# A selective-scan stage inside a vision tower: convolution moved to TensorE, drives in two banks, more exponents on GpSimd, calls reordered

## The chip, the cores and the metric

One Trainium2 chip (trn2), the program on all 8 of its cores, each with 4 of the 32 images. Time is device microseconds of the slowest core.

## The reference, cut to what matters

A vision tower: patch embedding, three attention blocks with feed-forward or mixture layers, then a stack of 16 Mamba layers, then one more mixture layer. The change touches only the stack of 16 layers. One layer, for a sequence of 36 tokens an image, with 192 channels, 384 inner channels, 16 states:

```python
def mamba_layer(x, p):
    h = rmsnorm(x, nw)
    u, z = jnp.split(jnp.einsum('blh,ch->blc', h, in_w), 2, axis=-1)
    u = jax.nn.silu(causal_conv(u, cw, cb))       # 4 taps along the tokens, each channel by itself
    proj = jnp.einsum('bli,ci->blc', u, xp_w)     # -> dt_r (48), Bm (16), Cm (16)
    dt = jax.nn.softplus(jnp.einsum('blr,ir->bli', dt_r, dtw) + dtb)
    A = -jnp.exp(a_log)
    # per token t: h = exp(dt_t * A) * h + (dt_t * u_t) * B_t ; y_t = sum_n h * C_t
    y = selective_scan(u, dt, A, Bm, Cm, dp)      # + u * D
    y = y * jax.nn.silu(z)
    return x + jnp.einsum('bli,hi->blh', y, ow)
```

## The kernel before

A core holds 4 images, 144 token columns. The Mamba stage (`l3_mamba`) cuts them into two groups of 2 images (W = 72 columns) that don't depend on each other, and runs 32 steps, layer by layer and group by group. Channels lie on partitions: 192 as 2 chunks of 96, the 384 inner channels as JC = 3 chunks of 128, so that an inner activation is a tile 128 x 216. The 16 states go in 8 units of 2, so that a unit is 128 x 432.

A step does the following. `square`, `mean`, `root` make the norm's factor; `u_proj` and `z_proj` project on TensorE (TensorE = PE; VectorE = DVE; ScalarE = ACT; GpSimd = POOL); `scale_u` (L1518) applies the factor. `taps` (L1534 and L1530) is the convolution, on VectorE: for each chunk one multiply with the bias and three multiply-adds, 12 instructions of 66 to 72 columns, into PSUM. `clip_u`, `exp_u` (three activations) and `silu_u` (L1572) follow, and the same for z. `low_proj` and `dt_proj` (L1597, L1619) with `exp_dt`, `series_dt`, `soften` (L1674 to L1688) make dt; `dt_u` (L1695) makes dt times u. `bc_proj` and `split` (L1628, L1640 to L1649) make the B and C rows in three bf16 parts, and `fill_d` and `fill_a` (L1701) spread them over all partitions into PSUM: B rows into a ring of two banks that VectorE reads, C rows into one bank that ScalarE copies to SBUF (`copy_rows`, L1735).

Then, for each unit: `drive_dve` (L1795) writes dt u B into one PSUM bank, `scan` (L1828) runs the recurrence over it, `read_pool` (L1815) multiplies by C on GpSimd, and `sum_y` (L1852) adds the states up on TensorE with an identity. The factors exp(dt A) come from ScalarE: for units 0 to 3 by one activation for each state and chunk (`decays`, L1751), for units 4 to 7 by a product on GpSimd (`exponents`, L1764) and one wide activation (`unit_decays`, L1776). `skip_y` (L1841) adds u D by diagonal weights, `gate` (L1864) multiplies by silu(z), `out_proj` (L1875) projects, `add_out` (L1883) adds to the residual. The next step of the same group, two steps on, needs that sum.

An fp32 matmul in the code is two records in the trace, a bf16 one is one.

What sets the order: each engine executes a list of calls written out by hand, one loop over the steps for each engine, with calls of neighbouring steps interleaved, and semaphores between them. The weights of a layer are loaded by SyncE into one of SLOTS = 3 slots, a new one as soon as both steps of the layer three before it are added; ScalarE then folds the norm's weights into the projection (`fold_norm`, L1467) at every second step. The drive has one bank, so that

```python
if s or unit:
    dve.wait_ge(sem["scanned"], UNITS * s + unit)
```

makes each drive wait for the scan in front of it.

## Time and profile before

| | us |
|---|---|
| median of 3 runs | 1029.02 (1026.67 to 1034.53) |
| the profiled execution | 1030.13 |
| its span, slowest core (core 0) | 1028.4 |
| spans of the eight cores | 1015.5 to 1028.4 |
| first and last `add_out` of the Mamba stage | 312.6 and 992.6 |

The span is the time from the first to the last instruction of a core. A row of a timeline that stands for several instructions gives the time that they cover together; neighbouring instructions of one engine overlap at their ends, so that the distance of two starts is what one costs in a dense stretch. The granted clock of TensorE is a share of full speed, 1.00 being 2.4 GHz and 0.50 being 1.2 GHz.

### The profile page before, as it was taken

To read this page: it belongs to the slowest core of one execution; us is meant where nothing else is said; L and a number is where in the kernel's file an instruction comes from. 1 tells how busy PE (TensorE), PEld (TensorE's weight loads), DVE (VectorE), ACT (ScalarE), POOL (GpSimd) and SP (SyncE) were. 2 spreads that over 40 slices of the span, in tenths; PEclk is the share of its full clock that TensorE was granted. 3 is DMA by queue.
4 is the path that set the end of the run, shared out by engine and by line. 5 is a ranking of instruction groups with operands and counts; after the bars stand their busy time and mean duration, and the time that the engine had idled before them with its cause. 6 is when DMAs were issued, how large, how long until landed. Compare 5 with 4: busy or idle time off the path is not lost. (4 is left out here: it accounts for less than half of the span.)

```text
span 1028.4 us, 17129 instructions; the slowest of 8 cores (1015.5 to 1028.4 us)
## 1 busy us (share of the span) xinstructions
PE 789.0 (77%) x5386; PEld 690.4 (67%) x5386; DVE 741.2 (72%) x1709; ACT 550.7 (54%) x1690; POOL 402.9 (39%) x409
## 2 busy tenths in 40 slices
PE   3755778678588898788888878888887888878856
PEld 2655667567477787677777767777776777767734
DVE  1363314231289988999999989998999999999951
ACT  2132231323366766666666756666766676665631
POOL 1000000010045654555555555565555565555540
PEclk9857857565668967988888888988898998888985
DMA  7303234100000110101011010101201011000010
GB/s 172 84 1 108 64 82 112 55 1 1 1 1 1 56 57 1 56 1 56 2 56 40 17 56 2 56 1 56 57 1 56 1 57 52 5 1 1 2 31 8
DMA packets 17267, 37.69 MB, mean 37 GB/s; under 512 B 4407, under 2 KB 11088, under 8 KB 16952
## 3 DMA queue, kind: packets, MB, share of 16 engines
q1 hardware_dynamic: 17176, 36.59, 13.0%
q8 instruction: 44, 0.72, 0.3%
q14 instruction: 47, 0.39, 0.1%
HBM read 36.47 MB, written 0.11 MB: 36 GB/s over the span
## 5 line engine op out<-in xcount | busy, mean ns | idle before, releaser
L1815 POOL TENSOR_TENSOR m_hid<-m_hid,m_rows 128x432 f32<-128x432 f32 x256 | 281.5, 1100 | 331.9 <-DVE m_hid L1828 324.3
L1852 PE MATMUL ps<-m_hid,ident 128*128 128x216 f32 x1024 | 295.6, 433 | 45.4 <-POOL m_hid L1815 42.4
L1828 DVE TENSOR_TENSOR_SCAN m_hid<-m_decay,ps 128x432 f32<-128x432 f32 x256 | 268.4, 1048 | 16.3 <-ACT m_decay L1776 4.2
L1852 PEld LDWEIGHTS ps<-m_hid,ident 128*128 128x128 f32 x1024 | 220.6, 235 | 71.5 <-POOL m_hid L1815 62.8
L1751 ACT ACTIVATE m_decay<-m_dt,m_a_neg 128x70 f32<-128x70 f32 x768 | 196.8, 339 | 68.0 <-DVE m_dt L1688 68.0
L1795 DVE TENSOR_TENSOR ps<-m_dtu,ps 128x432 f32<-128x432 f32 x256 | 155.2, 606 | 7.0 <-issue 0.4
L1764 POOL TENSOR_TENSOR m_exponent<-m_dt,m_a_neg 128x432 f32<-128x432 f32 x128 | 115.1, 919 | 0.0
L1701 PEld LDWEIGHTS ps<-m_parts,m_pick 96*128 96x128 bf16 x1024 | 61.2, 108 | 50.9 <-issue 44.3
L1701 PE MATMUL ps<-m_parts,m_pick 96*128 96x72 bf16 x1024 | 69.4, 208 | 33.8 <-ACT m_rows L1735 29.1
L1776 ACT ACTIVATE m_decay<-m_exponent 128x420 f32<-128x420 f32 x128 | 69.0, 541 | 0.3 <-POOL m_exponent L1764 0.3
L269 POOL MEMSET at_v<- 72x408 f32 x3 | 1.3, 435 | 149.1 <-POOLq L128 149.1
L1735 ACT ACTIVATE m_rows<-ps 128x432 f32<-128x432 f32 (+1 forms) x96 | 45.6, 475 | 25.4 <-PE ps L1701 25.4
L1530 DVE SCALAR_TENSOR_TENSOR ps<-m_us,m_w_mid,ps 128x70 f32<-128x70 f32 (+2 forms) x288 | 59.2, 286 | 0.0
L1477 PE MATMUL ps<-xn,m_w_in 96*128 96x72 f32 x384 | 55.5, 301 | 0.0
L1477 PEld LDWEIGHTS ps<-xn,m_w_in 96*128 96x128 f32 x384 | 51.7, 214 | 0.0
L1597 PE MATMUL ps<-m_u,m_w_mid 128*48 128x72 f32 x192 | 21.4, 257 | 38.3 <-DVE m_u L1572 38.1
L1477 PEld LDWEIGHTS ps<-m_hn,m_w_in 96*128 96x128 f32 x384 | 48.9, 196 | 1.5 <-DVE m_dt L1688 1.5
L1597 PEld LDWEIGHTS ps<-m_u,m_w_mid 128*48 128x48 f32 x192 | 15.5, 139 | 50.3 <-DVE m_u L1572 50.3
L1477 PE MATMUL ps<-m_hn,m_w_in 96*128 96x72 f32 x384 | 48.0, 276 | 1.3 <-DVE m_dt L1688 1.3
L1875 PE MATMUL ps<-m_yz,m_w_scan 128*96 128x72 f32 x384 | 42.3, 263 | 4.3 <-DVE m_yz L1864 0.5
L1875 PEld LDWEIGHTS ps<-m_yz,m_w_scan 128*96 128x96 f32 x384 | 37.5, 174 | 9.1 <-DVE m_yz L1864 9.1
L1657 ACT ACTIVATE m_size<-ps 128x216 f32<-128x216 f32 x32 | 11.2, 351 | 54.2 <-PE ps L1619 54.2
(278 smaller groups left out, 1195.2 us busy)
## 6 DMA issues: line engine op xcount, KB each, us to landing
m_w_in<-in_m_w_in SPq DMA_DIRECT2D x16, 576.0 KB
m_w_scan<-in_m_w_scan SPq DMA_DIRECT2D x16, 313.5 KB
m_w_mid<-in_m_w_mid SPq DMA_DIRECT2D x16, 223.5 KB
m_diag_d<-in_m_diag_d SPq DMA_DIRECT2D x16, 192.0 KB
moe_w<-in_moe_w SPq DMA_DIRECT2D x2, 1344.0 KB, 10.6
f_w<-in_f_w SPq DMA_DIRECT2D x4, 576.0 KB, 6.5
m_w_dt<-in_m_w_dt SPq DMA_DIRECT2D x16, 73.5 KB
f_w<-in_f_w SPq DMA_DIRECT2D x2, 384.0 KB
```

Source lines behind the costliest of these rows:

```text
L1477: last = pe.matmul(place, w_in[:, slot(s), k, first_col + j * 128:first_col + (j + 1) * 128], source[:, k, :], start=k == 0, stop=k == KC - 1)
L1530: dve.scalar_tensor_tensor(o, images(us[:, j, :])[:, :, :N - back], conv_w(s, j, 3 - back), o, ALU.mult, ALU.add).then_inc(sem["tapped"], 1)
L1701: last = pe.matmul(ps[:, bank, i * W:(i + 1) * W], pick[:, place, :], parts[:, s % 2, :], start=True, stop=True)
L1735: act.activation(rows[:, s % 2, r0:r1, :], ps[:, A_BANK, :(r1 - r0) * UW].rearrange("p (r t) -> p r t", t=UW), ACT.Copy).then_inc(sem["row ...
L1751: last = act.activation(images(decay[:, s % 2, n, j, :])[:, :, 1:], images(dt[:, s % 2, j, :])[:, :, 1:], ACT.Exp, scale=a_neg[:, slot(s), ...
L1764: engine.tensor_tensor(exponent_of(unit), every_state(dt[:, s % 2, :, :]), scales, ALU.mult).then_inc(sem["exponents_made"], 1)
L1776: act.activation(unit_of(decay, s, unit).rearrange(every_image, t=N)[:, :, 1:], exponent_of(unit).rearrange(every_image, t=N)[:, :, 1:], A ...
L1795: dve.tensor_tensor(driven(), every_state(dtu[:, s % 2, :, :]), row_of_dve(s, r), ALU.mult).then_inc(sem["row_used"], 1)
L1815: pool.tensor_tensor(mine, mine, spread(rows[:, s % 2, r, :]), ALU.mult).then_inc(sem["pool_read"], 1)
L1828: dve.tensor_tensor_scan(unit_of(hid, s, unit).rearrange("p n j t -> p (n j t)"), unit_of(decay, s, unit).rearrange("p n j t -> p (n j t)" ...
L1852: last = pe.matmul(ps[:, Y_BANK, :JW], ident[:, :], hid[:, s % 2, n, :, :].rearrange("p j t -> p (j t)"), start=False, stop=unit == SUM_OR ...
L1875: last = pe.matmul(ps[:CP, OUT_BANK, m * W:(m + 1) * W], w_scan[:, slot(s), j, ST + 1 + m * CP:ST + 1 + (m + 1) * CP], yz[:, j, :], start= ...
```

## The change

Only the Mamba stage and its weights change.

- The convolution goes to TensorE (`conv_u`): one matmul puts the bias into the bank (3 rows of `chunk_of` pick it), then for each chunk and tap a matmul with a 128 x 128 diagonal of the tap's weights adds the shifted columns, 12 in all. The diagonals are a new tensor of 768 KB a layer. `taps` is gone.
- The drives alternate between two PSUM banks; drive n waits for scan n - 2.
- B and C rows share a ring of two banks: `fill` number 2i puts the B rows of three units, number 2i + 1 their C rows, and the C rows of one group lie in the bank that the B rows of the next overwrite. So B fills wait for ScalarE's copy and C fills for the drives.
- GpSimd makes the exponents of units 2 to 7, ScalarE keeps the single activations for units 0 and 1.
- `root` writes the factor a second time, into PSUM, for `scale_x`; `series_dt` works in PSUM.
- SLOTS is 2 for 3; a layer's load is awaited as 6 transfers for 5.
- The order of the calls on all four engines is new. `z_proj` runs a step earlier, before the convolution; `skip_y` stands ahead of `out_proj`; `series_dt`, `soften` and `dt_u` stand together ahead of the step's first drive.

```diff
-SLOTS = 3
+SLOTS = 2
...
-EXPO_POOL = (4, 5, 6, 7)
+EXPO_POOL = (2, 3, 4, 5, 6, 7)
...
+            sp.dma_start(held["m_diag_c"][:, layer % SLOTS, :, :, :], a["m_diag_c"][layer]).then_inc(got, 16)
-            TAP_ORDER = tuple((j, back) for back in range(4) for j in range(JC))
-            U_BANK, DT_BANK, D_RING, Y_BANK, A_BANK, DRIVE_BANK, OUT_BANK = 0, 1, (2, 3), 4, 5, 6, 7
+            TAP_ORDER = tuple((j, back) for j in range(JC) for back in range(4))
+            CONV_BANK, DT_BANK, ROW_RING, Y_BANK, DRIVE_RING, OUT_BANK = 0, 1, (2, 3), 4, (5, 6), 7
-                    engine.wait_ge(weights[layer % SLOTS].sem, 80 * (layer // SLOTS + 1))
+                    engine.wait_ge(weights[layer % SLOTS].sem, 96 * (layer // SLOTS + 1))
...
+                    act.activation(mean_of(), lg[:, :], ACT.Exp, scale=-0.5).then_inc(sem["rstd_placed"], 1)
+                    dve.wait_ge(sem["rstd_placed"], s + 1)
...
+                def conv_u(pe, s):
+                    if not there(s):
+                        return
+                    pe.wait_ge(sem["u_scaled"], s + 1)
                     if s:
-                        dve.wait_ge(sem["u_ready"], s)
-                    for i, (j, back) in enumerate(TAP_ORDER):
-                        if back:
-                            dve.wait_ge(sem["tapped"], TAPS * s + TAP_ORDER.index((j, back - 1)) + 1)
-                            o = images(conv(j))[:, :, back:]
-                            dve.scalar_tensor_tensor(o, images(us[:, j, :])[:, :, :N - back], conv_w(s, j, 3 - back), o,
-                                                     ALU.mult, ALU.add).then_inc(sem["tapped"], 1)
-                        else:
-                            dve.wait_ge(sem["u_scaled"], s + 1)
-                            dve.tensor_scalar(conv(j), us[:, j, :], conv_w(s, j, 3), conv_w(s, j, 4), ALU.mult,
-                                              ALU.add).then_inc(sem["tapped"], 1)
-
+                        pe.wait_ge(sem["split2"], s)
+                    if s == 0:
+                        pe.wait_ge(sem["bias_got"], 32)
+                    pe.matmul(ps[:, CONV_BANK, :JW], conv_b[:, s // GROUPS, :], chunk_of[:, :], start=True, stop=False, skip_group_check=True)
+                    for j, back in TAP_ORDER:
+                        last = pe.matmul(images(conv(j))[:, :, back:], diag_c[:, slot(s), j, 3 - back, :], images(us[:, j, :])[:, :, :N - back],
+                                         start=False, stop=(j, back) == TAP_ORDER[-1], skip_group_check=True)
+                    last.then_inc(sem["convolved"], 1)
...
-                    act.activation(half_e[:, :], ed[:, :], ACT.Exp, scale=-0.5).then_inc(sem["halved"], 1)
+                    act.activation(half_of(), ed[:, :], ACT.Exp, scale=-0.5).then_inc(sem["halved"], 1)
-                    dve.tensor_tensor(series[:, :], half_e[:, :], ed[:, :], ALU.mult).then_inc(sem["seried"], 1)
+                    dve.tensor_tensor(half_of(), half_of(), ed[:, :], ALU.mult).then_inc(sem["seried"], 1)
...
+                def row_bank(s, i):
+                    return ROW_RING[(s * FILLS + i + 1) // 2 % 2]
...
+                def fill(pe, s, f):
+                    if not there(s):
+                        return
+                    which, kind = divmod(f, 2)
+                    if kind:
+                        if s or f > 1:
+                            before, fills_ago = (s, which - 1) if which else (s - 1, FILLS // 2 - 1)
+                            pe.wait_ge(sem["driven"], UNITS * before + min(UNITS, (fills_ago + 1) * ROWS_PER_BANK))
+                    elif s or f:
+                        pe.wait_ge(sem["rows_copied"], (s * FILLS + f) // 2)
+                    places = [state + ST * kind for group in units_of(which) for state in range(ST)[states(group)]]
+                    for at, place in enumerate(places):
+                        last = pe.matmul(ps[:, row_bank(s, f), at * W:(at + 1) * W], pick[:, place, :], parts[:, s % 2, :], start=True, stop=True)
+                    last.then_inc(sem["filled"], 1)
...
+                def driven(unit):
+                    return ps[:, DRIVE_RING[unit % 2], :STATES_PER_UNIT * JW]
...
+                def drive(dve, s, unit):
+                    if not there(s):
+                        return
+                    if s or unit >= 2:
+                        dve.wait_ge(sem["scanned"], UNITS * s + unit - 1)
+                    dve.wait_ge(sem["filled"], FILLS * s + 2 * (unit // ROWS_PER_BANK) + 1)
                     dve.wait_ge(sem["dtu_made"], s + 1)
-                    dve.tensor_tensor(driven(), every_state(dtu[:, s % 2, :, :]), row_of_dve(s, r),
-                                      ALU.mult).then_inc(sem["row_used"], 1)
+                    dve.tensor_tensor(driven(unit).rearrange("p (n j t) -> p n j t", n=STATES_PER_UNIT, j=JC), every_state(dtu[:, s % 2, :, :]),
+                                      row_of_dve(s, unit), ALU.mult).then_inc(sem["driven"], 1)
...
-                        pe.wait_ge(sem["low_copied"], s + 2)
+                        pe.wait_ge(sem["z_ready"], s + 2)
...
+                            read_pool(pool, s + 3, 0)
+                            exponents(pool, s + 3, 2)
...
+        "m_diag_c": np.ascontiguousarray(np.stack([on_diagonal(i["L3_attn_conv_w"][:, :, 0, k]) for k in range(4)], 3)),
+        "m_conv_b": np.ascontiguousarray(np.asarray(i["L3_attn_conv_b"]).reshape(LAYERS, JC, 128).transpose(1, 0, 2)),
```

TensorE, one step from a `sum_y` and fills on, before (m_hid is `sum_y`, m_parts a fill, m_hn `z_proj`, m_yz `out_proj`, m_diag_d `skip_y`, m_sq `mean`, xn `u_proj`, m_w_mid `low_proj` and then `bc_proj`):

```order
L1701 MATMUL ps<-m_parts,m_pick 128x72 x12
L1852 MATMUL ps<-m_hid,ident 128x216 x4
L1477 MATMUL ps<-m_hn,m_w_in 128x72 x6
L1875 MATMUL ps<-m_yz,m_w_scan 96x72 x6
L1841 MATMUL ps<-m_u,m_diag_d 128x72 x3
L1434 MATMUL ps<-m_sq,ones_mean 128x72 x2
L1701 MATMUL ps<-m_parts,m_pick 128x72 x6
L1477 MATMUL ps<-xn,m_w_in 128x72 x6
L1701 MATMUL ps<-m_parts,m_pick 128x72 x4
L1852 MATMUL ps<-m_hid,ident 128x216 x6
L1597 MATMUL ps<-m_u,m_w_mid 48x72 x3
L1628 MATMUL ps<-m_u,m_w_mid 96x72 x3
```

`out_proj` follows `z_proj` and precedes `skip_y`; nothing stands between the last `sum_y` of the three and `low_proj`. TensorE, the same part of a step, now (m_conv_b is the bias, m_diag_c the first of the convolution's matmuls):

```order
L1796 MATMUL ps<-m_u,m_diag_d 128x72 x3
L1827 MATMUL ps<-m_yz,m_w_scan 96x72 x6
L1691 MATMUL ps<-m_parts,m_pick 128x72 x6
L1804 MATMUL ps<-m_hid,ident 128x216 x2
L1431 MATMUL ps<-m_sq,ones_mean 128x72 x2
L1691 MATMUL ps<-m_parts,m_pick 128x72 x4
L1478 MATMUL ps<-xn,m_w_in 128x72 x6
L1804 MATMUL ps<-m_hid,ident 128x216 x2
L1478 MATMUL ps<-m_hn,m_w_in 128x72 x6
L1804 MATMUL ps<-m_hid,ident 128x216 x2
L1519 MATMUL ps<-m_chunk_of,m_conv_b 128x216
L1521 MATMUL ps<-m_us,m_diag_c 128x72
```

`skip_y` is first, both projections and three `sum_y` stand between `out_proj` and the convolution, whose other 11 matmuls follow. VectorE around the convolution, before (ps<-m_dtu is a drive, m_hid a scan, m_us `scale_u`):

```order
L1795 TENSOR_TENSOR ps<-m_dtu,ps 128x432
L1518 TENSOR_TENSOR m_us<-ps,m_rs 128x216
L1534 TENSOR_SCALAR ps<-m_us,m_w_mid 128x72 x3
L1530 SCALAR_TENSOR_TENSOR ps<-m_us,m_w_mid,ps 128x2x35 x3
L1530 SCALAR_TENSOR_TENSOR ps<-m_us,m_w_mid,ps 128x2x34 x3
L1530 SCALAR_TENSOR_TENSOR ps<-m_us,m_w_mid,ps 128x2x33 x3
L1542 TENSOR_SCALAR m_eu<-ps 128x216
L1828 SCALAR_TENSOR_TENSOR m_hid<-m_decay,ps 128x432
L1456 TENSOR_TENSOR m_hn<-xn,m_rs 96x144
L1795 TENSOR_TENSOR ps<-m_dtu,ps 128x432
L1572 TENSOR_TENSOR m_u<-m_eu,ps 128x216
```

and now, from `scale_u` to `silu_u`:

```order
L1509 TENSOR_TENSOR m_us<-ps,m_rs 128x216
L1783 SCALAR_TENSOR_TENSOR m_hid<-m_decay,ps 128x432
L1761 TENSOR_TENSOR ps<-m_dtu,ps 128x432
L1535 TENSOR_SCALAR m_ez<-ps 128x216
L1783 SCALAR_TENSOR_TENSOR m_hid<-m_decay,ps 128x432
L1761 TENSOR_TENSOR ps<-m_dtu,ps 128x432
L1783 SCALAR_TENSOR_TENSOR m_hid<-m_decay,ps 128x432
L1529 TENSOR_SCALAR m_eu<-ps 128x216
L1761 TENSOR_TENSOR ps<-m_dtu,ps 128x432
L1783 SCALAR_TENSOR_TENSOR m_hid<-m_decay,ps 128x432
L1562 TENSOR_TENSOR m_u<-m_eu,ps 128x216
```

The taps are gone, and three scans and two drives stand between `scale_u` and the clip that reads the convolution.

## Rows read from the trace of the kernel before

**Rows 1.** Page, part 1: busy us, share of the span and instructions of each engine.
```profile
PE 789.0 (77%) x5386; PEld 690.4 (67%) x5386; DVE 741.2 (72%) x1709; ACT 550.7 (54%) x1690; POOL 402.9 (39%) x409
```

**Rows 2.** Source view, L1883: count, duration in ns min/median/max, first and last start.
```profile
L1883 DVE TENSOR_TENSOR xn<-xn,ps x32: 275/275/301, 312.6 to 992.6; 96x144 f32<-96x144 f32 x32
```

**Rows 3.** Windows, add to add: length; busy PE, PEld, DVE, ACT, POOL; PEclk; DMA share, GB/s.
```profile
626.63:649.24 22.61, 18.34 (x131) 16.18 (x130) 20.78 (x46) 14.00 (x47) 12.23 (x13) 0.85 0.00 1
649.24:670.38 21.14, 17.37 (x130) 15.19 (x130) 19.98 (x45) 15.21 (x47) 12.22 (x13) 0.92 0.24 68
670.38:692.88 22.50, 19.07 (x128) 16.66 (x127) 20.24 (x45) 14.01 (x47) 12.93 (x14) 0.80 0.00 1
```

**Rows 4.** Windows, same columns, inside a stretch at either clock.
```profile
630.90:633.30 2.40, 2.40 (x16) 2.10 (x14) 2.37 (x12) 2.34 (x8) 0.76 (x1) 1.00 0.01 3
653.30:656.70 3.40, 3.40 (x11) 3.18 (x11) 3.37 (x13) 2.92 (x10) 0.96 (x1) 0.50 0.65 214
```

**Rows 5.** Timeline of PE: start us, us, engine, line, what, count; ... [idle before].
```profile
630.90 2.43 PE L1852 MATMUL ps<-m_hid,ident 128*128 128x216 f32 x12
...
647.71 1.24 PE L1875 MATMUL ps<-m_yz,m_w_scan 128*96 128x72 f32 x12
648.79 0.83 PE L1841 MATMUL ps<-m_u,m_diag_d 128*128 128x72 f32 x6
...
650.62 1.54 PE L1477 MATMUL ps<-xn,m_w_in 96*128 96x72 f32 x12
...
653.10 4.12 PE L1852 MATMUL ps<-m_hid,ident 128*128 128x216 f32 x12
657.74 0.58 PE L1597 MATMUL ps<-m_u,m_w_mid 128*48 128x72 f32 x6 [0.52 <-DVE m_u L1572]
658.25 0.73 PE L1628 MATMUL ps<-m_u,m_w_mid 128*96 128x72 f32 x6
659.07 0.86 PE L1619 MATMUL ps<-m_low,m_w_dt 49*128 49x72 f32 x6
```

**Rows 6.** Timeline of DVE in the same step.
```profile
649.43 0.60 DVE L1795 TENSOR_TENSOR ps<-m_dtu,ps 128x432 f32<-128x432 f32 x1
649.95 0.37 DVE L1550 TENSOR_SCALAR m_ez<-ps 128x216 f32<-128x216 f32 x1
...
652.19 0.38 DVE L1518 TENSOR_TENSOR m_us<-ps,m_rs 128x216 f32<-128x216 f32 x1 [0.26 <-PE ps L1477]
...
653.46 1.85 DVE L1530 SCALAR_TENSOR_TENSOR ps<-m_us,m_w_mid,ps 128x70 f32<-128x70 f32 x9
655.34 0.38 DVE L1542 TENSOR_SCALAR m_eu<-ps 128x216 f32<-128x216 f32 x1
```

**Rows 7.** Groups by form: busy us, mean ns of one, idle before.
```profile
L1776 ACT ACTIVATE m_decay<-m_exponent 128x420 f32<-128x420 f32 x128 | 69.0, 541 | 0.3 <-POOL m_exponent L1764 0.3
...
L1815 POOL TENSOR_TENSOR m_hid<-m_hid,m_rows 128x432 f32<-128x432 f32 x256 | 281.5, 1100 | 331.9 <-DVE m_hid L1828 324.3 <-ACT m_rows L1735 7.6
L1764 POOL TENSOR_TENSOR m_exponent<-m_dt,m_a_neg 128x432 f32<-128x432 f32 x128 | 115.1, 919 | 0.0
```

**Rows 8.** Timeline of ACT in the same step.
```profile
644.73 4.49 ACT L1751 ACTIVATE m_decay<-m_dt,m_a_neg 128x70 f32<-128x70 f32 x18 [1.81 <-DVE m_dt L1688]
...
655.76 0.38 ACT L1553 ACTIVATE m_eu<-m_eu 128x216 f32<-128x216 f32 x1 [0.35 <-DVE m_eu L1542]
656.17 0.38 ACT L1555 ACTIVATE m_eu<-m_eu 128x216 f32<-128x216 f32 x1
...
659.96 0.35 ACT L1657 ACTIVATE m_size<-ps 128x216 f32<-128x216 f32 x1 [1.38 <-PE ps L1619]
```

**Rows 9.** Windows: the stretch of a layer's weight load; last the DMA share and GB/s.
```profile
652.00:655.00 3.00, 2.18 (x12) 1.96 (x12) 2.70 (x12) 2.94 (x11) 2.26 (x3) 0.71 1.01 292
```

**Rows 10.** Timeline of POOL and DVE around `dt_u`.
```profile
644.15 1.10 POOL L1815 TENSOR_TENSOR m_hid<-m_hid,m_rows 128x432 f32<-128x432 f32 x1 [0.95 <-DVE m_hid L1828]
...
644.73 0.76 DVE L1695 TENSOR_TENSOR m_dtu<-m_dt,m_u 128x216 f32<-128x216 f32 x1
```

More of the change, by code:

```diff
@@ L1473, in fold_norm_next, with in_proj @@
                         fold_norm(act, s // GROUPS + 1)
[L1475 removed]
+                def in_proj(pe, s, place, first_col, source):
                     for k in range(KC):
[L1477 to L1478 removed]
+                        last = pe.matmul(place, w_in[:, slot(s), k, first_col:first_col + 128], source[:, k, :], start=k == 0, stop=k == KC - 1)
                     return last
@@ L1694, in dt_u @@
                     dve.wait_ge(sem["stepped"], s + 1)
[L1695 to L1705 removed]
+                    dve.tensor_tensor(dtu[:, s % 2, :, :], dt[:, s % 2, :, :], u_of(s), ALU.mult).then_inc(sem["dtu_made"], 1)
+                def fill(pe, s, f):
                     if not there(s):
                         return
+                    which, kind = divmod(f, 2)
                     if s == 0 and f == 0:
```

365 lines of the change are left out of this document (154 added, 211 removed).

## The prediction

> **What bounds the kernel now.** I read the page's busy times first, to see that no engine is full over the whole span: TensorE stands at 77% and VectorE at 72% [rows 1]. Then the row of the last VectorE instruction of a step, the residual add of L1883. It occurs 32 times, from 312.6 to 992.6, so the 31 distances between them are 21.94 us on average, 680 of the 1028 us [rows 2]. All that the change touches lies there, so the question is the length of one step. Then three consecutive steps by windows [rows 3]: 22.61, 21.14 and 22.50 us long. In all of them VectorE is busy for 20 to 21 us, so it is nearly full and is the bound. TensorE is busy for 17.4 to 19.1 us, and its granted clock is lowest where the step is long (0.92 in the short one, 0.85 and 0.80 in the long ones). At half clock the same twelve matmul records of `sum_y` take 4.12 us, where they take 2.43 at full clock [rows 4, 5].
>
> VectorE's timeline [rows 6] shows what fills it. From the start of `scale_u` to the start of the clip behind the twelve taps pass 655.34 - 652.19 = 3.15 us, 2.66 of them the taps. It also shows the price of waiting for one's predecessor: a drive row followed by an independent instruction gives way after 0.52 us (649.43 to 649.95), though it lasts 0.60; a drive followed by its own scan holds it up for about 0.7.
>
> **The change, part by part.** Per step of 32.
>
> VectorE. The twelve taps go: 2.66 us. With two drive banks a drive no longer waits for the scan in front of it, and most scans no longer stand right behind their own drive: 8 such pairs at about 0.15 us, 1.2 us. `series_dt` reads and writes PSUM instead of SBUF, which I price below. The rest stays. 21.1 - 2.7 - 1.2 leaves VectorE with about 17.2 us of work, so it would no longer be the bound.
>
> TensorE. Twelve fp32 matmuls with 128x128 weights and 66 to 72 columns are added, 24 records, and one bias matmul of 216 columns, 2 records. The nearest row is `skip_y`, diagonal weights too: 6 records in 0.83 us [rows 5]. Group spans overlap by about 0.15 (the out projection lasts 1.24 but the next group starts 1.08 behind it), so 6 records cost 0.68 and 24 cost 2.7; the bias costs 2.43/12 x 2 = 0.4; together 3.1 us, plus 0.15 for the last one to end. Bounds: 24 records at the rate of `u_proj` (1.54/12) give 3.1 and with the bias 3.5; everything at half clock gives 6.5. A lower end: if all of it fell into waits of TensorE it would cost nothing there. TensorE then holds about 18.3 + 3.2 = 21.5 us by busy time at the present mix of clocks, or 17 to 18 at full clock. That is nearly all of a 20 us step.
>
> ScalarE. Twelve activations of units 2 and 3 go (18 of them take 4.49 us, so 3.0) and two wide ones come in (541 ns each, about 1.0), with one extra exponential for the norm (about 0.2) [rows 7, 8]. A gain of 1.8 us, at 14 to 15 us of load: hidden, worth nothing by itself. GpSimd gets two more exponent products of 0.92 us: 8 x 1.10 + 6 x 0.92 = 14.3 us, still below the step [rows 7]. They stand behind `read_pool` of units 0 and 1, so scans 2 and 3 now hang on scans 0 and 1 through GpSimd and ScalarE; laid out by hand the scans wait 0.5 us there, beside a longer TensorE leg, so nothing is added.
>
> The shared row banks add waits: fill 2 overwrites the bank whose C rows ScalarE copies out, and behind it on TensorE stand `sum_y` 7 and with it the `gate`. By hand the copy, which follows `exp_dt` on ScalarE, is done 0.2 to 0.3 us before TensorE wants the bank. I cost it at nothing; if it comes late, each tenth is a tenth on the chain. It could not gain anything.
>
> DMA. 768 KB of diagonal weights a layer are added, and with two slots for three a layer's load begins only after both steps of the layer two before it. In one 3 us window of the present load 292 GB/s are moved [rows 9], so, as an estimate, 1.4 MB take some 5 to 6 us and 2.15 MB would take 8 to 9. The layer's first use, `fold_norm`, is one step less 2 us later, about 18 us. Hidden; if the load took twice as long it would just reach the fold.
>
> **The new loop.** Where VectorE has 17 us of work, a chain decides: `gate` of the last step, then TensorE in its written order, back to VectorE for the next `dt_u`, which stands before the next `gate`. At full clock, from the rows of both engines with the overlap taken off [rows 5, 6] (the bf16 fills, short beside them, are estimated at 0.2 and 0.13):
> TensorE from the gate to the end of the convolution: `skip_y` 0.68 (now ahead of `out_proj`), `out_proj` 1.09, fill 0.2, `sum_y` 0.76, `mean` 0.5 (a third of `u_proj`'s records), fill 0.13, `u_proj` 1.39, `sum_y` 0.76, `z_proj` 1.39, `sum_y` 0.76, convolution 3.25: 10.9 us without a pause; `square` and `mean`'s input, the row copies and GpSimd's products are each ready before TensorE comes to them.
> Then clip 0.4, three passes of the sigmoid, 0.41 apart and 0.38 long, 1.25 with hand-off [rows 8], `silu_u` 0.6 (0.2 of it behind scan 6), `low_proj`, `bc_proj` and `dt_proj` 0.5 + 0.6 + 0.9 = 2.0 [rows 5], three ScalarE passes 1.2 [rows 8], series, soften, step 0.4 each, `silu_z` 0.3, `dt_u` 0.4, first drive 0.5, `gate` 0.35, and eight hand-offs between engines of about 0.05: 8.6 us.
> Sum 19.5 us. In every second step ScalarE folds the next layer's weights before decay 3, `square` and the row copy; by hand that delays TensorE by 0.6 us, so 0.3 on average: 19.8.
> Clock: TensorE pauses for only some 1.5 us of such a step, far less than now, so I expect a grant above the best step's 0.92, say 0.95. Then a tenth of 20.6 us, 2.1, runs at half clock, half of it is lost, and three quarters of that lies on the chain: 0.8. Period 20.6 us.
>
> `dt_u` stands in this sum at 0.4 where the present row shows 0.76. In that row GpSimd's product of unit 7 runs from 644.15 to 645.25, across it; `dt_u` is the instruction with both inputs in SBUF, as rows 10 show, and `scale_u`, of the same size with one input in PSUM, takes 0.38 [rows 6, 10]. In the new order GpSimd is idle from the end of unit 7 until scan 0.
> The Trainium skill (SBUF — State Buffer, SBUF: two separate sides) says that VectorE with two SBUF inputs and GpSimd take turns on one shared port pair, the later one blocked for the whole instruction. The row agrees (0.76 against 0.38). By that rule the same products that shorten `dt_u` now could not hold up a `series_dt` that reads PSUM either.
>
> Sum: 31 x (21.94 - 20.6) = 41.5 us off the profiled execution of 1030.1 us (span 1028.4 and 1.7 around it): 988.6. The profiled execution lies 1.1 us above the median of the runs shown (1029.0), which makes 988. The 270 us before the first step and the 36 after the last add are the same code and cost the same; the fuller first load lies in that time.
>
> **Rivals.**
> A, slower: TensorE takes VectorE's place as the bound and its clock still falls as it does now. For it: more than half of the chain's 19.5 us is TensorE's, and 0.80 to 0.85 is what two of three steps are granted [rows 3]. 10.9 + 2.0 = 13 us of the chain are TensorE work at full clock; at 0.82 they take 15.9, 2.9 more, so 19.8 + 2.9 = 22.7 us a step: 31 x 0.76 = 24 us more than now, 1054. It decides (slower by over 1%) from a period of 22.3, a grant below 0.84 on the chain. Against it: those falls stand beside 3.4 to 4.3 us without a matmul in a step (22.61 less 18.34, 22.50 less 19.07) [rows 3], and the new step leaves some 1.5.
> B, slower: the taps' matmuls write at odd columns, 35, 34 and 33 at a time, and run at half rate, with 3 us more on the chain: 23.6 us, 1030 + 51 = 1081. No row shows such a matmul on TensorE; the taps of before write the same places from VectorE, nine in 1.85 us, without a loss [rows 6].
> The Trainium skill (PSUM — Partial Sum Buffer, Specifications (TRN2)) says that PSUM is kept in 8-byte cachelines and that a non-contiguous access pattern slows matmuls significantly. No run here shows it.
> C, no change: the gain is eaten by small waits that a layout by hand misses (ScalarE blocked behind a row copy, fills waiting for banks shared with the copied rows). It takes 1.4 us a step of them: 1030, within 1%.
> D, faster still: the clock is never lowered and VectorE's scans fill all waits; 19.5 us a step, 955.
>
> **How the numbers follow.** Forecast 0.58; D 0.12; C 0.13; A 0.12; B 0.05. A measurement of this kernel can tell about 1%, 10 us. Faster by over 1%: forecast and D and part of C, 0.74. Within 1%: 0.11. Slower by over 1%: A, B less the part of A that stays near zero, 0.15. The range for 8 in 10 runs from D's 955 to 1034, which leaves out most of A, and B; the forecast's own range is 964 to 1007, from a grant of 1.0 (19.8 us a step) to one of 0.90 (13/0.90 - 13 = 1.4 more, 21.2 us).
>
> **What would show it.** The residual adds 20 to 21 us apart; the clip behind the convolution ends a wait for TensorE in each step; the convolution's 24 records in about 3 us; VectorE busy for 17 to 18 us of a step; TensorE's idle time under 2 us and its granted clock at 0.95; `dt_u` at 0.4; fold never waiting for a load. Wrong if the adds are more than 22 us apart, if the clock in the steps is below 0.88, if the convolution takes over 4 us at full clock, or if the largest wait of VectorE is one for ScalarE's decays.

## The result and the profile after

The changed kernel takes 1063.7 us (median of 4 runs, 1059.4 to 1066.7) beside 1031.8 us (4 runs, 1026.7 to 1037.2) of the kernel before: a ratio of 1.031, interval 1.024 to 1.038. Forecast were 988 us and a range of 955 to 1034. The kernel is slower, and the time lies outside the range. An execution in which the cores of one half of the chip ran at a lower clock than the others isn't compared, which below leaves one of the four with four units of exponents, and two of the four with `fill` 2 moved on the changed kernel (1102.8 and 1108.2 us).

The first line to read is the page's busy row [rows 1 of before]. VectorE has lost 74 us of work and TensorE has gained 80:

```profile
PE 869.2 (82%) x6218; PEld 764.3 (72%) x6218; DVE 667.4 (63%) x1325; ACT 505.4 (48%) x1402; POOL 454.8 (43%) x473
```

The row of the residual add [rows 2] tells where the time went: count, duration in ns, first and last start.

```profile
L1835 DVE TENSOR_TENSOR xn<-xn,ps x32: 299/299/301, 323.6 to 1026.7; 96x144 f32<-96x144 f32 x32
```

The 31 distances now average 22.68 us, where they averaged 21.94. So of the 33.5 us by which the profiled span grew (1061.9 less 1028.4) 31 x 0.74 = 23.0 lie in the steps. The first add has moved from 312.6 to 323.6, which is 11.0 more, and the rest behind the last add is 0.6 shorter.

The windows of two steps [rows 3] have the same columns as before: length, busy PE, PEld, DVE, ACT, POOL, granted clock, DMA.

```profile
666.03:688.39 22.36, 19.80 (x154) 17.45 (x154) 17.98 (x32) 13.85 (x38) 13.85 (x15) 0.92 0.31 99
688.39:711.99 23.60, 21.03 (x154) 18.50 (x154) 17.98 (x32) 12.59 (x38) 13.85 (x15) 0.86 0.01 2
```

All steps but the last are of these two kinds, 18 at 0.92 and 12 at 0.86. VectorE has 18.0 us of work in a step of 22 to 24, so it is no bound any more, and nor is GpSimd with 13.9. TensorE stands idle for 2.6 us a step, and its clock is no better than the 0.92 of a good step of before. What waits shows in the view of waits (who waited, for whom; us in all, times, longest):

```profile
DVE m_yz L1816 <- PE ps L1804: 94.3, 32, 5.0
POOL m_hid L1770 <- ACT m_rows L1704: 57.6, 32, 8.5
PE ps L1691 <- DVE m_parts L1627: 44.7, 31, 1.5
```

The `gate` (L1816) waits in every step, 2.9 us on average, for the last `sum_y` of the step before (L1804). TensorE in its turn waits 1.45 us in every step, ahead of `fill` 0 (L1691), for the last instruction of `split` (L1627). The timeline of the step's end shows how one follows from the other:

```profile
678.11 0.73 PE L1607 MATMUL ps<-m_u,m_w_mid 128*96 128x72 f32 x6
678.35 0.39 ACT L1704 ACTIVATE m_rows<-ps 128x288 f32<-128x288 f32 x1
678.77 0.89 PE L1599 MATMUL ps<-m_low,m_w_dt 49*128 49x72 f32 x6
678.82 2.15 POOL L1770 TENSOR_TENSOR m_hid<-m_hid,m_rows 128x432 f32<-128x432 f32 x2 [1.65 <-ACT m_rows L1704]
679.14 0.28 DVE L1621 SCALAR_TENSOR_TENSOR m_rest<-m_first,m_rest_of,ps 96x72 f32<-96x72 bf16 x1
679.46 0.50 DVE L1623 CAST m_second<-m_rest 96x72 bf16<-96x72 f32 x1
680.00 1.05 DVE L1627 SCALAR_TENSOR_TENSOR m_parts<-m_second,m_rest_of,m_rest 96x72 bf16<-96x72 bf16 x1
681.11 0.37 PE L1691 MATMUL ps<-m_parts,m_pick 96*128 96x72 bf16 x6 [1.45 <-DVE m_parts L1627]
681.31 0.97 PE L1804 MATMUL ps<-m_hid,ident 128*128 128x216 f32 x4
...
682.32 1.65 PE L1804 MATMUL ps<-m_hid,ident 128*128 128x216 f32 x4
682.39 0.38 DVE L1673 TENSOR_TENSOR m_dtu<-m_dt,m_u 128x216 f32<-128x216 f32 x1
682.89 0.61 DVE L1761 TENSOR_TENSOR ps<-m_dtu,ps 128x432 f32<-128x432 f32 x1
683.76 0.56 PE L1691 MATMUL ps<-m_parts,m_pick 96*128 96x72 bf16 x6
684.13 1.79 PE L1804 MATMUL ps<-m_hid,ident 128*128 128x216 f32 x4
685.95 0.38 DVE L1816 TENSOR_TENSOR m_yz<-m_zs,ps 128x216 f32<-128x216 f32 x1 [2.45 <-PE ps L1804]
...
687.44 1.10 POOL L1770 TENSOR_TENSOR m_hid<-m_hid,m_rows 128x432 f32<-128x432 f32 x1 [6.48 <-DVE m_hid L1783]
```

Read it from the gate at 685.95 upwards. VectorE has its first drive behind it at 683.50 and then stands still for 2.45 us. TensorE has no pause between 681.11 and 685.92, so the gate is late because `fill` 0 began late, and because the `sum_y` groups take 1.65 and 1.79 us where the one at 681.31 takes 0.97: half clock. `fill` 0 began late because `m_parts` took 1.05 us. That is the price of an overlap: GpSimd multiplies the rows of units 6 and 7 from 678.82 to 680.97, right across it, since only then had ScalarE copied the third rows (678.35). The groups by form give the mean of all 32 (busy us, mean ns):

```profile
L1627 DVE SCALAR_TENSOR_TENSOR m_parts<-m_second,m_rest_of,m_rest 96x72 bf16<-96x72 bf16 x32 | 32.9, 1029 | 1.1
...
L1623 DVE CAST m_second<-m_rest 96x72 bf16<-96x72 f32 x32 | 15.4, 481 | 1.1
```

The same groups of the kernel before, with the gate's (its idle time stands behind the second bar):

```profile
L1864 DVE TENSOR_TENSOR m_yz<-m_zs,ps 128x216 f32<-128x216 f32 x32 | 11.4, 355 | 2.3 <-PE ps L1852 2.3
...
L1649 DVE SCALAR_TENSOR_TENSOR m_parts<-m_second,m_rest_of,m_rest 96x72 bf16<-96x72 bf16 x32 | 9.3, 290 | 1.1
...
L1644 DVE CAST m_second<-m_rest 96x72 bf16<-96x72 f32 x32 | 6.3, 198 | 1.1
```

There the two took 290 and 198 ns, in a stretch in which GpSimd had nothing to do, and the gate waited for 2.3 us in the whole program.

The extra 11 us ahead of the first add lie in the filling of the loop, where the clock is mostly half and the chain has nothing beside it. (The slowest cores are compared here; on all eight the first add stands at 306.6 to 312.6 before and at 317.1 to 323.6 now, 12 us later on average.) There the convolution of step 0 takes 5.39 us, and VectorE and all behind it wait for it:

```profile
274.05 5.39 PE L1521 MATMUL ps<-m_us,m_diag_c 128*128 128x72 f32 x24
...
279.47 0.38 DVE L1529 TENSOR_SCALAR m_eu<-ps 128x216 f32<-128x216 f32 x1 [5.95 <-PE ps L1521]
```

By the first scan the changed kernel is 2.8 us late (289.3 against 286.5). The other 8 come in the first pass up to the add. There the next convolution takes 5.39 us as well, and TensorE is granted 0.59 from 290 to 323, where it was granted 0.73 from 290 to 312 before; how the 8 us divide isn't shown.

### The profile page after: what moved, and what is told of

It reads as the page before. It is cut to its first block and busy times, and to the rows that moved or that the text cites. A ratio compares the mean times of both kernels' runs of the same rounds, so it can differ in the third digit from the quotient of the medians.

```text
span 1061.9 us, 18173 instructions; the slowest of 8 cores (1051.9 to 1061.9 us)
## 1 busy us (share of the span) xinstructions
PE 869.2 (82%) x6218; PEld 764.3 (72%) x6218; DVE 667.4 (63%) x1325; ACT 505.4 (48%) x1402; POOL 454.8 (43%) x473
## 5 line engine op out<-in xcount | busy, mean ns | idle before, releaser
L1804 PE MATMUL ps<-m_hid,ident 128*128 128x216 f32 x1024 | 308.9, 435 | 5.1 <-POOL m_hid L1770 5.0
L1783 DVE TENSOR_TENSOR_SCAN m_hid<-m_decay,ps 128x432 f32<-128x432 f32 x256 | 267.9, 1047 | 13.9 <-ACT m_decay L1744 11.7
L1804 PEld LDWEIGHTS ps<-m_hid,ident 128*128 128x128 f32 x1024 | 213.7, 234 | 11.2 <-POOL m_hid L1770 6.3
L1732 POOL TENSOR_TENSOR m_exponent<-m_dt,m_a_neg 128x432 f32<-128x432 f32 x192 | 172.4, 918 | 0.0
L1744 ACT ACTIVATE m_decay<-m_exponent 128x420 f32<-128x420 f32 x192 | 105.8, 551 | 91.9 <-POOL m_exponent L1732 88.9
L1691 PE MATMUL ps<-m_parts,m_pick 96*128 96x72 bf16 x1024 | 78.7, 221 | 51.8 <-DVE m_parts L1627 44.7
L1691 PEld LDWEIGHTS ps<-m_parts,m_pick 96*128 96x128 bf16 x1024 | 66.9, 116 | 75.0 <-DVE m_parts L1627 49.1
L1521 PEld LDWEIGHTS ps<-m_us,m_diag_c 128*128 128x128 f32 x768 | 93.0, 200 | 9.0 <-issue 9.0
L1719 ACT ACTIVATE m_decay<-m_dt,m_a_neg 128x70 f32<-128x70 f32 x384 | 98.1, 340 | 0.6 <-DVE m_dt L1666 0.6
L1521 PE MATMUL ps<-m_us,m_diag_c 128*128 128x72 f32 (+3 forms) x768 | 97.6, 286 | 0.0
L1816 DVE TENSOR_TENSOR m_yz<-m_zs,ps 128x216 f32<-128x216 f32 x32 | 12.1, 379 | 94.3 <-PE ps L1804 94.3
L1796 PEld LDWEIGHTS ps<-m_u,m_diag_d 128*128 128x128 f32 x192 | 24.5, 195 | 32.2 <-issue 32.2
L1796 PE MATMUL ps<-m_u,m_diag_d 128*128 128x72 f32 x192 | 28.2, 284 | 17.5 <-DVE m_yz L1816 17.5
```

The costliest lines, as they stand in the source:

```text
L1521: last = pe.matmul(images(conv(j))[:, :, back:], diag_c[:, slot(s), j, 3 - back, :], images(us[:, j, :])[:, :, :N - back], start=False, st ...
L1691: last = pe.matmul(ps[:, row_bank(s, f), at * W:(at + 1) * W], pick[:, place, :], parts[:, s % 2, :], start=True, stop=True)
L1719: last = act.activation(images(decay[:, s % 2, n, j, :])[:, :, 1:], images(dt[:, s % 2, j, :])[:, :, 1:], ACT.Exp, scale=a_neg[:, slot(s), ...
L1732: engine.tensor_tensor(exponent_of(unit), every_state(dt[:, s % 2, :, :]), scales, ALU.mult).then_inc(sem["exponents_made"], 1)
L1744: act.activation(unit_of(decay, s, unit).rearrange(every_image, t=N)[:, :, 1:], exponent_of(unit).rearrange(every_image, t=N)[:, :, 1:], A ...
L1783: dve.tensor_tensor_scan(unit_of(hid, s, unit).rearrange("p n j t -> p (n j t)"), unit_of(decay, s, unit).rearrange("p n j t -> p (n j t)" ...
```

## The experiments

Theory T, from the rows above: the loss in the steps is two things with one source. `split` beside GpSimd's products makes `fill` 0 about 1 us late, and the clock falls behind the pause that this leaves on TensorE. Rivals: the new order of calls on TensorE (`fill` 2 or `skip_y` in the road to the gate), six units of exponents, and the convolution on TensorE as such. Ratios are to the kernel before on the same chip.

**The remainder in PSUM.** `split`'s last two instructions then have one input in SBUF each. The products stay where they are.

```diff
-                rest = sb(st, "m_rest", [3 * BCR, W])
+                rest = ps[:3 * BCR, 0, JW + W:JW + 2 * W]
...
-                        pe.wait_ge(sem["split2"], s)
+                        pe.wait_ge(sem["split4"], s)
```

> The changed kernel with one edit: split's intermediate m_rest lies in PSUM, so that split's last two instructions on VectorE have at most one input in SBUF. In the changed kernel the gate waits 2.9 us a step for sum_y of unit 7, and m_parts takes 1029 ns. Theory T (the tail from split through fill 0, sum_y 5 to 7 to the gate is the chain; it is late by split stretched by GpSimd's products, 1.06 us, and by the half clock that follows TensorE's pause of 1.45 us): m_parts falls to 0.3 us, the pause to about 0.4, at least 0.9 us a step go, 1035 us or less; if the clock then no longer falls, another 1.5 and more, down to 990. Rival R1 (only the half clock makes the tail late, whatever the split does): within 1% of 1064. Rival R2 (TensorE's sheer amount of work is the bound): within 1% of 1064 too, with the gate still waiting 2.9 us.

Measured: 989.1 us (988.6 to 989.5), ratio 0.961, interval 0.958 to 0.965, just past the 990 to which T went. By form, and in the timeline with the products still across `split`:

```profile
L1627 DVE SCALAR_TENSOR_TENSOR m_parts<-m_second,m_rest_of,ps 96x72 bf16<-96x72 bf16 x32 | 9.1, 285 | 1.1
L1623 DVE CAST m_second<-ps 96x72 bf16<-96x72 f32 x32 | 7.3, 229 | 1.1
```

```profile
639.43 2.15 POOL L1770 TENSOR_TENSOR m_hid<-m_hid,m_rows 128x432 f32<-128x432 f32 x2 [1.73 <-ACT m_rows L1704]
...
640.35 0.28 DVE L1627 SCALAR_TENSOR_TENSOR m_parts<-m_second,m_rest_of,ps 96x72 bf16<-96x72 bf16 x1
640.69 0.54 PE L1691 MATMUL ps<-m_parts,m_pick 96*128 96x72 bf16 x6 [0.42 <-DVE m_parts L1627]
```

The overlap is there, the stretching is gone, and the pause is 0.42 us. Two of the windows, 2.1 and 2.6 us shorter than the pair shown for the changed kernel (other steps at full clock take 20.3):

```profile
626.56:648.01 21.45, 19.79 (x154) 17.70 (x154) 17.05 (x34) 13.54 (x38) 13.94 (x15) 0.92 0.33 104
648.01:667.79 19.78, 18.38 (x154) 16.35 (x154) 17.23 (x32) 13.02 (x40) 13.78 (x15) 1.00 0.00 1
```

```profile
L1835 DVE TENSOR_TENSOR xn<-xn,ps x32: 293/301/302, 320.6 to 951.7; 96x144 f32<-96x144 f32 x32
```

The adds are 20.36 us apart on average, 2.3 less than in the changed kernel. So 74.6 us between the two medians (in ratios, 1.031 to 0.961), more than the whole loss, hang on where one tile of 96x72 lies.

**The copy first.** The other way to part the two: the remainder stays in SBUF and GpSimd's products come earlier.

```diff
+                            copy_rows(act, s, 2)
                             copy_low(act, s + 1)
-                            copy_rows(act, s, 2)
```

> The changed kernel with ScalarE's copy of the third rows ahead of copy_low, nothing else. GpSimd's products of units 6 and 7 then begin some 1.3 us earlier and are over before split's last instruction. Theory T (two inputs in SBUF beside a busy GpSimd stretch VectorE's instructions): m_parts falls from 1029 ns to near 300, the cast before it stays long; the pause before fill 0 shrinks by 0.6 to 0.7 us, the stretch at half clock with it in part: 1025 to 1040 us, taken 1032. Rival P (these two instructions are slow by their form, whatever GpSimd does): m_parts stays near 1030 ns and the time at 1060 to 1066. Rival C (the copy now delays copy_low, and the leg through dt grows by 0.3 us): 1070 or more.

Measured: 991.4 us (986.5 to 992.9), ratio 0.961, interval 0.954 to 0.967; below the range that T gave.

```profile
L1623 DVE CAST m_second<-m_rest 96x72 bf16<-96x72 f32 x32 | 10.8, 338 | 1.1
...
L1627 DVE SCALAR_TENSOR_TENSOR m_parts<-m_second,m_rest_of,m_rest 96x72 bf16<-96x72 bf16 x32 | 9.3, 290 | 1.1
```

P falls: the instruction with both inputs in SBUF takes 290 ns once the products end before it. The pause ahead of `fill` 0 fell to 0.53 us, 0.92 less and not 0.6 to 0.7, and the clock went with it as in the first experiment. T had counted only part of the clock, hence a range that lies too high. Two edits by different means, which both end the collision and so bring `fill` 0 forward, give the same time. That shows the collision to be the source of the loss in the steps.

**Matmuls in the pause.** The clock part alone: the collision stays, `fill` 0 stays late, and TensorE does idle work in its pause.

```diff
+                def keep_warm(pe, s):
...
+                    if s:
+                        pe.wait_ge(sem["scanned"], UNITS * s)
+                    for _ in range(5):
+                        pe.matmul(ps[:, DRIVE_RING[0], :W], ident[:, :], ident[:, :W], start=True, stop=True)
...
+                            keep_warm(pe, s + 1)
                             fill(pe, s + 1, 0)
```

> The changed kernel with five matmuls of 72 columns without use (identity by identity, into the drive bank that is free then) put between dt_proj and fill 0, where TensorE pauses for 1.45 us. Theory T: the work fits in the pause (5 x 0.25 us), the clock no longer falls right behind it, sum_y 5 to 7 take 0.97 instead of 1.79 us, and 1.5 us of a 22.3 us step and 2.7 us of a 23.6 us step go: 1064 - 31 x 1.9 = 1005, at least below 1040. R1 expects the same. R2 (amount of work) expects it slower, by 31 x 1.2 = 37 us, 1100. Rival R3 (the clock doesn't follow the pause): the clock row stays at 0.92 and 0.86 and the time within 1%.

Measured: 1009.8 us, ratio 0.981, interval 0.977 to 0.985.

```profile
704.70:725.77 21.07, 20.05 (x164) 17.56 (x164) 18.22 (x33) 13.06 (x42) 13.87 (x15) 1.00 0.01 2
725.77:746.59 20.82, 19.51 (x164) 17.46 (x164) 18.00 (x33) 13.06 (x36) 13.86 (x15) 1.00 0.35 106
```

Of the first 30 steps 29 are like these, at full clock. The row of the add gives 646.9 us for the 31 distances, 20.87 each:

```profile
L1843 DVE TENSOR_TENSOR xn<-xn,ps x32: 299/300/302, 326.1 to 973.0; 96x144 f32<-96x144 f32 x32
```

The idle matmuls end before `split` does, so `fill` 0 is still released by it and still late. That gives the share of the clock in the changed kernel's step: 22.68 less 20.87, 1.81 us.

**Both, and where the matmuls matter.** The remainder in PSUM, and one matmul (two records; the expectation says four) into an idle bank ahead of `low_proj`, `fill` 0 and `skip_y`.

```diff
+                            keep_warm(pe, s + 1, DT_BANK, JW, 1)
                             low_proj(pe, s + 1)
...
+                            keep_warm(pe, s + 1, DRIVE_RING[0], 0, 1)
                             fill(pe, s + 1, 0)
...
+                            keep_warm(pe, s, CONV_BANK, 0, 1)
                             skip_y(pe, s)
```

> The remainder tile in PSUM (as e1_rest_psum), and one matmul of TensorE into an idle bank (4 records, about 0.3 us) ahead of low_proj, of fill 0 and of skip_y, in pauses that e1's trace shows as 0.45, 0.42 and 0.56 us. Theory (T, the clock part): the half clock comes behind the pauses ahead of low_proj and fill 0; of e1's steps every second was 21.46 us at clock 0.92 and the others 19.78 at 1.00. With the pauses mostly filled nearly all steps take 19.8 to 19.9, so 989 less some 14 times 1.6 us: 967 us, clock above 0.90. Rival R (the clock falls whatever is done in these pauses): the fillers cost 0 to 0.1 us a step and nothing else moves, 989 to 993 us.

Measured: 981.6 us (977.6 to 984.5), ratio 0.951, interval 0.943 to 0.958. Every step but the last of its trace runs at 1.00, as T says, but it gains 7.6 us on the first experiment and not 22: in that one only 10 of 30 steps had fallen to 0.92 in the profiled execution, and every second step lasts 20.3 at full clock too. Without the matmul ahead of `skip_y`:

> e5_psum_fill with the matmuls ahead of low_proj and of fill 0 alone, none ahead of skip_y. If the pauses beside split and low_proj are the ones behind which the clock falls, all steps stay at full clock and the time is e5's within 3 us, 978 to 984. If the pause of 0.56 us ahead of skip_y counts as much, every third step or more falls to clock 0.92 and the time lies at 986 to 990.

Measured: 979.8 us (978.1 to 981.0), ratio 0.949, interval 0.945 to 0.953, the same within the scatter. The pause of 0.56 us ahead of `skip_y` stays and does no harm that these times show.

```profile
563.94:584.20 20.26, 19.41 (x158) 17.04 (x158) 17.30 (x32) 13.41 (x42) 13.86 (x15) 1.00 0.01 1
584.20:604.06 19.86, 18.75 (x158) 16.90 (x158) 17.07 (x32) 12.95 (x35) 13.85 (x15) 1.00 0.35 112
```

One step of its first 30 fell, to 0.92. Its adds:

```profile
L1843 DVE TENSOR_TENSOR xn<-xn,ps x32: 293/301/302, 321.6 to 942.4; 96x144 f32<-96x144 f32 x32
```

This version beats both kernels.

**The order of calls on TensorE.** `out_proj` ahead of `skip_y`:

```diff
-                            skip_y(pe, s)
                             out_proj(pe, s - 1)
+                            skip_y(pe, s)
```

> The changed kernel with out_proj ahead of skip_y on TensorE, as it was before the change. The prediction costed skip_y ahead of it at 0.68 us on the chain, but both stand on TensorE ahead of mean and u_proj, in either order. Theory T: TensorE has no pause between the gate and the end of the convolution, so the sum is the same and the time within 1% of 1064, only add_out 0.7 us earlier. Rival (the residual add and the square behind it decide when mean starts, or VectorE's wait at the add holds up its scans): 0.7 us a step less, 1042.

Measured: 1065.3 us, ratio 1.035, interval 1.030 to 1.039: nothing, as expected. `fill` 2 behind `out_proj`, out of the road to the gate:

```diff
-                            fill(pe, s, 2)
                             sum_y(pe, s - 1, 7)
                             skip_y(pe, s)
                             out_proj(pe, s - 1)
+                            fill(pe, s, 2)
                             fill(pe, s, 3)
```

> The changed kernel with fill 2 (B rows of units 3 to 5, first read by drive 3) moved on TensorE from ahead of sum_y 7 to behind out_proj. Theory T: the gate comes one fill earlier, 0.19 us at full clock and 0.4 at half, so 6 to 12 us less, 1052 to 1058, as fill 2 then costs its time in the next leg (which takes back as much): between 1052 and 1064. If the wait of fill 2 for ScalarE's copy of the C rows were what makes the gate late, 1 us a step goes: 1033.

Measured: 1104.1 us (1102.8 and 1108.2 in the two that are compared), ratio 1.075, interval 1.068 to 1.081. The expectation failed. Two of its windows:

```profile
579.82:600.32 20.50, 18.04 (x160) 16.38 (x156) 17.99 (x33) 12.74 (x35) 13.69 (x15) 1.00 0.34 108
681.59:712.96 31.37, 29.36 (x160) 26.41 (x157) 18.30 (x33) 13.16 (x36) 12.88 (x13) 0.61 0.23 71
```

At full clock the order is as good as hoped, 20.5 us a step, with the same pause of 1.45 us ahead of `fill` 0. But 7 of the 31 steps are granted 0.55 or 0.61 and take 31 to 34. So the move was tried again where the pauses are short, with and without the idle matmuls:

> e1_rest_psum with fill 2 behind out_proj, as e3_fill2_late had it on the changed kernel (1104 us, though its steps at full clock took 20.5 us). Theory (K): the move takes 0.6 us from the road to the gate and e3 lost only by the clock, behind a pause of 1.45 us; here the pause is 0.4 us, so the clock falls about as in e1, and 32 times 0.4 to 0.6 us go: 970 to 978 us. Rival (L): the move itself makes the clock fall, because it puts nothing between sum_y 6 and sum_y 7 and lets TensorE pause longer elsewhere; then the clock is below e1's 0.86 and the time above 995 us.

> e5_psum_fill (981.6 us, full clock in all steps of its trace) with fill 2 behind out_proj. By K the clock stays full and 32 times 0.4 to 0.6 us go: 963 to 970 us. By L the clock falls in spite of the matmuls in the pauses: above 985 us.

Measured: 989.4 us (ratio 0.959, interval 0.954 to 0.963) and 980.7 us (0.951, 0.946 to 0.955). L fails: the clock falls about as often as without the move, in 12 of 30 steps against 10 and, with the matmuls, in 4 against none. Of K the clock's part holds, but the gain doesn't come: the steps at full clock last 19.7 to 20.3 us, as they did. Once `fill` 0 is on time the gate no longer waits for TensorE (5.7 us in all in the best version, two times), so there is nothing for `fill` 2 to free. Why the same move let the clock fall so far beside the long pause isn't explained.

**Four units of exponents again.**

```diff
-EXPO_POOL = (2, 3, 4, 5, 6, 7)
+EXPO_POOL = (4, 5, 6, 7)
...
-                            exponents(pool, s + 3, 2)
...
-                            exponents(pool, s + 3, 3)
...
-                            unit_decays(act, s + 1, 2)
+                            decays(act, s + 1, 4)
+                            decays(act, s + 1, 5)
...
-                            unit_decays(act, s + 1, 3)
+                            decays(act, s + 1, 6)
+                            decays(act, s + 1, 7)
```

> The changed kernel with the exponents of units 2 and 3 back on ScalarE (12 decays of 0.25 us in place of two activations of 0.55 us), so ScalarE has 1.9 us more a step and GpSimd 1.8 us less; all else as changed. Theory T (GpSimd's load is no part of the miss; only its products of units 6 and 7 beside split are, and these don't move): root comes 0.9 us later, which z_proj's place mostly hides; 1060 to 1085 us, taken 1070. Rival G (six units are too much for GpSimd, its exponents delay the scans): below 1050 us.

Measured: 1075.3 us in the one execution that can be compared, so there is no interval; ratio 1.046. G falls, and the time lies in T's range, 5 us above what was taken. Two of its windows:

```profile
386.54:407.64 21.10, 18.61 (x154) 16.28 (x154) 17.99 (x33) 14.81 (x46) 12.15 (x13) 1.00 0.33 105
614.56:638.45 23.89, 21.40 (x154) 18.50 (x154) 17.99 (x32) 15.58 (x48) 12.12 (x13) 0.86 0.30 93
```

Every step from the tenth to the last but one was granted 0.86 (21 in all), where with six units 12 were; but 5 of the first nine ran at 1.00 and none did there, so the mean grant of the first 30 is 0.89 against 0.90. The steps are longer at equal grant: 23.89 against 23.60 us at 0.86, 22.71 against 22.2 to 22.4 at 0.92. So about 0.3 us of ScalarE's extra 1.9 show in a step and the rest is hidden, and the work moved to GpSimd is worth some 10 us. Which wait carries the 0.3 isn't shown.

**The convolution on VectorE again**, upon the first experiment: the twelve taps of before stand right behind `scale_u`, the new order stays otherwise.

```diff
                             scale_u(dve, s + 2)
+                            conv_u(dve, s + 2)
...
-                            conv_u(pe, s + 1)
```

> e1_rest_psum with the convolution back on VectorE (the 12 tap instructions of before right behind scale_u, into the same bank), order of the calls otherwise as changed. Theory T (the move of the convolution does take the bound from VectorE): VectorE goes from 17.1 to 19.8 us of work a step, with its waits a step of 20.8 to 21.5 us, TensorE has 3.5 us less to do and pauses more, so a lower clock; 989 plus 32 times 1.0 to 1.7, taken 1030 us. Rival M (conv on TensorE is what costs, by load and by the leg's 3.5 us): at or below 985 us.

Measured: 1100.8 us, ratio 1.069, interval 1.061 to 1.078. The sign is T's, the size isn't: 112 us more, where 41 were expected. TensorE now stands still for 3.2 us between two `sum_y` in many steps, and the clock falls to 0.73 to 0.79:

```profile
613.55:637.72 24.17, 19.23 (x128) 16.64 (x128) 19.67 (x45) 12.90 (x39) 13.96 (x15) 0.79 0.00 1
```

To take the clock out, TensorE got idle matmuls in the place of the convolution, and ahead of `low_proj` and `fill` 0:

```diff
                             sum_y(pe, s, 2)
+                            keep_warm(pe, s + 1, DT_BANK, JW, 12)
...
```

> e8_psum_conv_on_vector, which ran its steps in 24.2 to 25.5 us at clock 0.73 to 0.79 with a pause of 3.2 us on TensorE where the convolution had been, with matmuls of TensorE into an idle bank in that place (12 of 72 columns, 24 records, as many as the convolution had) and in the two pauses of e11_psum_fill_two. TensorE then has e11's work and VectorE the convolution. Theory T: in e8 the clock fell behind the 3.2 us and cost 2.5 to 3.5 us a step; at full clock VectorE's 2.7 us more leave a step of 20.9 to 21.8 us, so 979.8 plus 32 times 0.8 to 1.7: 1006 to 1035 us, clock above 0.84. Rival V (e8's steps are long because VectorE and GpSimd are late, whatever the clock): 1070 us or more at a full clock. Rival W (the convolution costs nothing on VectorE once the clock holds): 978 to 990 us.

Measured: 1120.1 us, ratio 1.089, interval 1.083 to 1.095. It didn't take the clock out, so the time answers nothing. Two of its steps ran at full clock all the same (21.66 and 21.95 us), and the first carries the comparison:

```profile
388.74:410.40 21.66, 18.40 (x156) 16.80 (x156) 19.56 (x45) 13.07 (x35) 13.86 (x15) 1.00 0.32 103
636.21:661.33 25.12, 22.68 (x156) 20.63 (x156) 19.55 (x44) 13.95 (x38) 13.95 (x15) 0.80 0.29 88
```

21.66 us against 19.86 and 20.26: at equal clock the convolution on VectorE costs this step 1.4 to 1.8 us, with VectorE busy for 19.6 us of it. The other of the two is 0.3 us longer, and there are no more. TensorE has about as many records as in the best version (156, and 158 there), but it stands still for 2.4 to 3.3 us a step, where the best version does for 0.9 to 1.1. Its timeline in the second of these windows shows three pauses:

```profile
645.39 1.00 PE L1821 MATMUL ps<-m_hid,ident 128*128 128x216 f32 x4 [0.57 <-POOL m_hid L1787]
...
647.28 1.60 PE L1821 MATMUL ps<-m_hid,ident 128*128 128x216 f32 x4 [0.76 <-POOL m_hid L1787]
...
649.66 0.95 PE L1588 MATMUL ps<-m_u,m_w_mid 128*48 128x72 f32 x6 [0.44 <-DVE m_u L1570]
```

So the idle matmuls stood in the place of the convolution, but not where TensorE now waited for GpSimd's products. The step at full clock has these pauses too (0.57, 0.77 and 1.21 us), so why the clock fell in the others is open.

## Why the prediction was wrong

- **VectorE is the bound and falls to about 17.2 us a step: right in the number, by luck in part.** It is 17.1 to 17.3 us where `split` isn't stretched, 18.0 in the changed kernel. But the sum started from 21.1, the length of the short step, where [rows 3] have 20.0 us of work in it, and took off 1.2 for scans and drives. Their rows last as before (scans 1048 and 1049 ns, drives 606 and 604), so that most of the 1.2 was waiting and not work; the two errors nearly cancel. The last two experiments on the convolution show from the other side that its move is worth having at equal clock.
- **The convolution at 3.1 us: right.** 24 records in 2.89 us at full clock, and 0.63 as the span of the bias. Rival B doesn't hold: forms of 70, 68 and 66 columns take 282 to 283 ns a record, `skip_y` takes 284 for 72 in a row (below, busy us and mean ns in the changed kernel). The Trainium skill (PSUM — Partial Sum Buffer, Specifications (TRN2)) says that a non-contiguous access pattern slows matmuls; for these runs of 33 to 35 columns the trace doesn't agree.

```profile
L1521 PE MATMUL ps<-m_us,m_diag_c 128*128 128x66 f32 x192 | 38.3, 282 | 0.0
...
L1796 PE MATMUL ps<-m_u,m_diag_d 128*128 128x72 f32 x192 | 28.2, 284 | 17.5 <-DVE m_yz L1816 17.5
```

- **The chain of 19.5 us, 19.8 with the fold: right for the chain that was written down.** The best version takes 20.03 us a step (620.8 us over 31 distances). In its step of 19.86 us TensorE needs 11.4 from `skip_y` to the end of the convolution, where 10.9 were forecast, and the rest takes 8.5, where 8.6 were. `dt_u` takes 0.38 us, as forecast.
- **"In the new order GpSimd is idle from the end of unit 7 until scan 0": the step that failed.** The sentence is true (6.48 us idle ahead of 687.44) and was asked of the wrong instruction. The end of unit 7 itself had moved, behind ScalarE's copy, to 680.97. `dt_u` at 682.39 is clear of it and `split` isn't. The present row of `dt_u` had shown the price of such an overlap; the prediction applied it to that one instruction and not to every instruction of VectorE whose operands lie in SBUF alone. What the runs showed in its place: `m_parts` takes 1029 ns for 290, `fill` 0 begins 1.45 us after TensorE was free for it, and with the overlap gone a step is 2.3 us shorter. The Trainium skill (SBUF — State Buffer, SBUF: two separate sides) gives the same rule, that the later of the two is blocked; 290 against 1029 ns agrees.
- **The second way into the gate was never summed.** The prediction follows `u` through `dt_u` to the drive and the gate. It counts `bc_proj` there as TensorE's time, but has no line for the way that leads through it: `split`, `fill` 0, three `sum_y` and two more fills. It took `dt_u` to be the last to arrive, and it costed that piece through the row banks alone ("I cost it at nothing"). The wait for the bank did cost nothing: `fill` 2 starts as soon as `sum_y` 6 is done. But from `fill` 0 to the end of `sum_y` 7 pass 4.8 us at this clock (681.11 to 685.92), and that way ended last. At full clock the late `fill` 0 costs 0.84 us a step (20.87 against 20.03).
- **The clock: a grant of 0.95, 0.8 us.** Measured 0.92 and 0.86, 1.8 us. "TensorE pauses for only some 1.5 us" was 2.6, of which 1.45 in one piece. With the collision gone the grant is 0.92 to 1.00 (mean 0.97), near what was forecast. The size of this term was missed, and the first experiment and the copy moved forward show that most of the miss goes with the collision.
- **"The 270 us before the first step cost the same": wrong by 11 us.** The first pass through the loop has no neighbour to hide behind and ran mostly at half clock, with a convolution of 5.39 us laid bare; a new order has to be priced in its filling too. Most of the loss remains in the best version (first add at 321.6 on its slowest core, 9 us later than before).
- **The rivals.** A's number (1054) was nearest to the result, and its period (22.7) is the measured one; the clock, its mechanism, is the largest part of what was missed in a step (1.0 of 2.1 us). But it added 2.9 us for the clock where 1.81 were measured and nothing for the late `fill` 0, and the grant below 0.84 that it asked for didn't come (0.92 and 0.86), so that its period is met by luck in part. C named small waits that a layout by hand misses. No case had a transfer of load onto the gate's second way.

In one line: 20.03 of sound chain, 0.84 for the late `fill` 0 and 1.81 for the clock make 22.68 us, where 19.8 + 0.8 were forecast; 31 x 2.1 = 65 us, and 11 of the filling of the loop, are the miss.

## What to carry to other kernels

When a plan moves an instruction of GpSimd, list all instructions of VectorE that will run beside it and look at where their operands lie; one small tile in PSUM, or one call earlier on a third engine, was worth more here than the rearrangement lost. Where a loop is closed by an instruction with several inputs, sum every way into it, not the longest one of the old order. And where TensorE carried the chain here, a pause had two prices, its own length (0.84 us a step) and the clock behind it (1.81 us); matmuls without purpose in the pause were a cheap cure for the second, but this has to be measured, since it didn't work everywhere.
